# Another order of one loop body on four engines: a two-stage transformer block whose six layers run as 51 software-pipelined bodies

## The chip, the cores and the metric

One core of one Trainium2 chip runs the kernel. The metric is device microseconds (us) of one execution; lower is better. The engines are named PE (TensorE: matmuls and transposes; PEld is its weight load), ACT (ScalarE), DVE (VectorE), POOL (GpSimd) and SP (which issues the DMAs).

## The reference

The input x is 8 sequences of 256 tokens with 128 features. Two stages follow each other, each inside `x = x + layernorm(stage(layernorm(x)))`. The first is one attention layer with 16 heads of 8. The second, which the change touches, is six layers, each cut here to what matters:

```python
def attn_layer(x, Wqkv, qs, ksc, Wo):            # 16 heads of 64, window of 32 tokens and the one before
    q, k, v = split(x @ Wqkv)                     # 128 -> 3 * 1024
    q, k = l2norm(q) * qs, l2norm(k) * ksc
    q = q * cos * scale + rotate_half(q) * sin * scale
    k = k * cos / scale + rotate_half(k) * sin / scale
    return local_attention(q, k, v) @ Wo          # softmax(8 * q k^T + mask) v
def ffn_layer(x, g, bln, W1, b1, W2, b2):         # layernorm, 128 -> 2 * 341, a * gelu(gate), 341 -> 128
for i in range(6):
    x = attn_layer(shift_tokens(x), ...) + x
    x = ffn_layer(shift_tokens(x), ...) + x
```

`shift_tokens` moves the second half of the features one token back.

## The kernel before

The first stage (`build_global`) takes about the first 360 us and is not touched. `build_layers` runs the second stage as a pipeline over n = layer * 8 + sequence, 48 in all. In body n of the loop, sequence n is in part F (projection and rotation), n-1 in part A (attention), n-2 in part C (output projection, residual, mean and variance) and n-3 in part E (feed-forward). So there are 51 bodies, of which 45 (n = 3 to 47) hold all four parts; the first and last three hold some.

Each engine has its own copy of the body, a function `step` that calls small functions in an order written out by hand. An engine works through its own list strictly in that order; between engines there are only semaphores: each small function waits for counts and adds to its own. What a body costs is therefore set by the four lists and by which list has to stand still for which other.

What the small functions do, with the line by which the profile knows them:

- F. POOL `prepare` (L856 to L859) splits x into a high and a low part for exact products (two casts, two subtractions), once `values(a, 3)` of the body has read the old split. PE `raw(u)`, u = 0 to 7 (L1290 to L1292): three matmuls make one 128x512 tile of q and k in one of two PSUM banks, so `raw(u)` waits until tile u-2 was read. ACT `square(u)` (L939) and DVE `rotate(u)` (L1128, waits for `square(u)`) read it. DVE `sum_squares(u)` (L1132, u = 0, 2, 4, 6, two tiles each) and `roots` (L1141 to L106) make the inverse norms. POOL `add_turned(u)` (L875, L876) adds the two rotated halves; `rotate(u)` needs `add_turned(u-4)`. PE `values(j)` (L1304 to L1306) makes v; j = 0, 1 at the end of the body, j = 2, 3 at the start of the next. ACT `copy_values(j)` (L955) takes it out of PSUM; j = 0 waits for the last `weigh_values`.
- A. POOL `apply_norms(u)` (L884); PE `transpose_qk(u)` (L1316), two banks, and ACT `copy_qk(u)` (L948); PE `scores(pair)` (L1333, L1339) for two of four groups of heads, after four (later all eight) `copy_qk`; DVE `center(g)` (L1153, L1154) subtracts the row maximum; ACT `probs(g)` (L960) is Exp; PE `transpose_probs(g)` (L1347), ACT `copy_pT(g)` (L965), PE `weigh_values(g)` (L1361), DVE `take_o(g)` (L1162, L1163).
- C. PE `transpose_o(k)` (L1372), ACT `copy_oT(k)` (L978), PE `project_out(half)` (L1382), DVE `add_attention` (L1168), ACT `align` (L1002, L1003), PE `means` (L1390), DVE `deviate` (L1173), ACT `square_dev` (L1008), PE `variances` (L1397). The variance goes through the same `roots`.
- E. ACT `diagonals` (L983), PE `spread_root` (L1403), DVE `norm_x` (L1178, L1179), PE `hidden(j)` (L1415, L1416), j = 0, 1, 2 in two PSUM banks, ACT `gelu(j)` (L1015), DVE `gate(j)` (L1183), PE `ffn_out` (L1421), DVE `add_ffn` (L1188). `hidden(2)` waits for `gate(0)`.

ACT needs a different table for Gelu than for Exp. Copy and Square run with either. So each full body has two table loads (ACT_TABLE_LOAD), one ahead of `gelu(0)` (shown under L1015) and one ahead of `probs(0)` (under L960). They are not written in the kernel; they are put there when it is built.

In the first body of a layer ACT also rounds the last three parts of the next weights (`split_high`, L996) and POOL takes the rest (`split_low`, L866), DVE scales the rotation table (L1113); in the last body of a layer the first three parts are split. SP moves v (three DMAs a body), loads the weights of the next layer, and waits only for semaphores.

Of the kernel before, what the change touches and what calls it, by code (L numbers as in the profile page):

```python
# [644 lines left out]
def build_layers(nc, x1, X, idf, idb, stage, w_loaded, w_qkv, qk_scale, w_o, ffn_par, w_1, w_2, rot, w_mask, out):  # L645
# [6 lines left out]
    with ctx:  # L652
# [181 lines left out]
        def _(pool):  # L834
# [55 lines left out]
            def step(n, b, F, A, C, E, first=None, following=None):  # L890
# [13 lines left out]
                if F:  # L904
                    add_turned(n, 0)
                    add_turned(n, 1)
                if A:
                    apply_norms(n-1, 5, F)
                    apply_norms(n-1, 6, F)
                if F:  # L910
                    add_turned(n, 2)
                    add_turned(n, 3)
                if A:
                    apply_norms(n-1, 7, F)
                if F:
                    add_turned(n, 4)
# [14 lines left out]
        def _(act):  # L931
# [85 lines left out]
            def step(n, b, F, A, C, E, first=None, following=None):  # L1017
# [5 lines left out]
                bt = (b + B - 2) % B  # L1023
                if A:
                    copy_values(a, 2)
                if C:
                    copy_oT(t, 0)
                    copy_oT(t, 1)
                    copy_oT(t, 2)
                    copy_oT(t, 3)  # L1030
                if F:
                    square(n, 0)
                    square(n, 1)
                if E:
                    diagonals(r, n)
# [3 lines left out]
                if F:  # L1039
                    square(n, 2)  # L1040
                if A:
                    copy_qk(a, 1)
                if F:
                    square(n, 3)
                if E:
                    gelu(r, 0)
                if A:
                    copy_qk(a, 2)
                if E:
                    gelu(r, 1)  # L1050
                if A:
                    copy_qk(a, 3)
                if E:
# [28 lines left out]
                if A:  # L1082
                    probs(a, 2)
                    probs(a, 3)
                    copy_pT(a, 2)
                    copy_pT(a, 3)
                if C:
                    square_dev(t)
                if F:
                    square(n, 7)  # L1090
                    copy_values(n, 0)
# [10 lines left out]
        def _(dve):  # L1102
# [88 lines left out]
            def step(n, b, F, A, C, E, first=None):  # L1191
# [9 lines left out]
                if F:  # L1201
                    rotate(n, 0)
                    rotate(n, 1)
# [4 lines left out]
                if C:  # L1208
                    add_attention(t, bt)
                if F:  # L1210
                    rotate(n, 2)
                if E:
                    gate(r, 0)
                if F:
                    sum_squares(n, 2)
# [11 lines left out]
                if F:  # L1227
                    sum_squares(n, 4)
                    rotate(n, 5)
                if A:  # L1230
                    take_o(a, 0)
                    center(a, 2)
                    center(a, 3)
                    take_o(a, 1)
                if F:
                    rotate(n, 6)
                if E:
                    add_ffn(r, br)
# [6 lines left out]
                if F:  # L1245
                    sum_squares(n, 6)
# [27 lines left out]
        def _(pe):  # L1274
# [149 lines left out]
            def step(n, b, F, A, C, E):  # L1424
# [4 lines left out]
                if C:  # L1429
                    transpose_o(t, 0)  # L1430
                    transpose_o(t, 1)
                if A:
                    values(a, l, 3)
                if C:
                    transpose_o(t, 2)
                    transpose_o(t, 3)
                    project_out(t, 0)
                if F:
                    raw(n, l, 0)
                    raw(n, l, 1)  # L1440
# [6 lines left out]
                if F:  # L1447
                    raw(n, l, 2)
                if A:
                    transpose_qk(a, 1, C)  # L1450
                if F:
                    raw(n, l, 3)
# [6 lines left out]
                if A:  # L1459
                    transpose_qk(a, 3, C)  # L1460
                if E:
                    hidden(r, 2, C)
                if A:
                    scores(a, 0)
                    transpose_qk(a, 4, C)
                if F:
                    raw(n, l, 4)
                if A:
                    transpose_qk(a, 5, C)
                if F:  # L1470
                    raw(n, l, 5)
                if C:
                    means(t, E)
                if A:
                    transpose_probs(a, 0)
                    transpose_qk(a, 6, C)
                    transpose_qk(a, 7, C)
                    transpose_probs(a, 1)
                if F:
                    raw(n, l, 6)  # L1480
# [4 lines left out]
                if E:  # L1485
                    ffn_out(r)
# [4 lines left out]
                if A:  # L1491
                    transpose_probs(a, 3)
                    weigh_values(a, 2)
                if F:
                    values(n, l, 0)
                if C:
# [127 lines left out]
```

## Time and profile before

| | |
|---|---|
| time, median of 3 runs | 2152.06 us (2150.28 to 2159.03) |
| time of the profiled execution | 2146.33 us |
| its span, first to last instruction | 2144.5 us |
| mean granted TensorE clock over the span | 0.944 |
| PE busy | 1825.7 us (85%) |
| DVE busy | 1649.2 us (77%) |
| ACT busy | 1312.1 us (61%) |
| POOL busy | 1111.5 us (52%) |

Between instructions of one engine, the time from start to start is what counts; the durations overlap a little, since the next one starts while the last one drains. A busy PE is not PE at its peak, because the ends of its matmuls are modelled.

### The profile page before, as it was taken

The page shows a single profiled execution, that of the slowest core. Times are in us where ns is not written, and L with a number is a line of the kernel's source. Part 1 is how long each engine was busy: PE and PEld are TensorE (multiplying, and loading weights), DVE is VectorE, ACT ScalarE, POOL GpSimd, SP SyncE. Part 2 cuts the span into 40 slices and gives each one's busy share as a digit, 9 for nine tenths or more (in the row PEclk, how much of TensorE's full clock was granted, in tenths as well). Part 3 has the DMA queues.
Part 4 walks back from the last instruction along what each step waited for, and adds up shares of the span by engine and source line. Part 5 has one row for each costly group of instructions (what it writes and reads, how often), then busy time and mean ns, then how long its engine had stood idle before and what let it go on. Part 6 is the DMA issues. An engine that isn't in the chain of part 4 may idle for free. (4 is left out here: it accounts for less than half of the span.)

```text
span 2144.5 us, 84773 instructions
## 1 busy us (share of the span) xinstructions
PE 1825.7 (85%) x33929; PEld 1442.9 (67%) x33929; DVE 1649.2 (77%) x3079; ACT 1312.1 (61%) x2485; POOL 1111.5 (52%) x1423
## 2 busy tenths in 40 slices
PE   4988860788998999999999999999999999999983
PEld 3555540567776777777777777777777777777762
DVE  6889874777787878787777878788778787878754
ACT  3667651356666666666666766666666666666651
POOL 3000001764667565666565766567665667565620
PEclk8688785799999999999999999999999999999997
DMA  2000001110101110102010111010210101010100
GB/s 66 13 20 29 29 33 42 48 37 19 35 18 35 60 44 17 35 17 74 28 35 17 35 57 46 17 35 21 70 40 23 35 17 45 28 35 17 35 19 20
DMA packets 27860, 72.25 MB, mean 34 GB/s; under 512 B 7139, under 2 KB 12686, under 8 KB 27022
## 3 DMA queue, kind: packets, MB, share of 16 engines
q1 hardware_dynamic: 25726, 70.29, 11.0%
q10 hardware_dynamic: 2064, 1.05, 0.2%
q8 instruction: 41, 0.67, 0.1%
q14 instruction: 29, 0.24, 0.0%
HBM read 21.22 MB, written 5.37 MB: 12 GB/s over the span
## 5 line engine op out<-in xcount | busy, mean ns | idle before, releaser
L1128 DVE TENSOR_TENSOR cs<-rawb,rots 128x1024 f32<-128x1024 f32 x384 | 462.7, 1216 | 158.0 <-ACT sq L939 158.0
L875 POOL TENSOR_TENSOR part<-cs 128x256 f32<-128x256 f32 x384 | 283.6, 739 | 467.4 <-DVE cs L1128 467.4
L884 POOL TENSOR_TENSOR part<-part,nrm 128x512 f32<-128x512 f32 x384 | 391.6, 1046 | 9.9 <-DVE nrm L106 2.9
L939 ACT ACTIVATE sq<-rawb 128x512 f32<-128x512 f32 x384 | 232.5, 605 | 158.1 <-PE rawb L1292 155.0
L876 POOL TENSOR_TENSOR part<-cs 128x256 f32<-128x256 f32 x384 | 281.4, 733 | 0.0
L1132 DVE TENSOR_REDUCE nrm<-sq 128x16 f32<-128x1024 f32 x192 | 232.5, 1211 | 33.7 <-ACT sq L939 33.7
L960 ACT ACTIVATE pr<-pr 128x512 f32<-128x512 f32 x192 | 121.0, 630 | 184.0 <-DVE pr L1154 183.5
L1316 PE MATMUL wide<-idf,part 128*128 128x128 f32 x1536 | 225.4, 275 | 1.8 <-POOL part L884 1.8
L1290 PE MATMUL rawb<-wh,xh 128*128 128x512 f32 x384 | 181.2, 472 | 49.3 <-POOL xl L859 30.2
L1316 PEld LDWEIGHTS wide<-idf,part 128*128 128x128 f32 x1536 | 181.8, 141 | 29.5 <-POOL part L884 2.3
L948 ACT ACTIVATE qT<-wide 128x512 f32<-128x512 f32 x192 | 115.0, 599 | 123.2 <-PE wide L1316 123.2
L1361 PE MATMUL wide<-V,pT 64*32 64x65 f32 x12288 | 166.5, 226 | 24.7 <-ACT kT L948 16.3
L1382 PE MATMUL tb<-OT,wo 128*128 128x256 f32 x768 | 182.4, 381 | 0.0
L1347 PE MATMUL scb<-idf,pr 128*128 128x128 f32 x768 | 126.4, 288 | 57.8 <-ACT pr L960 57.7
L1361 PEld LDWEIGHTS wide<-V,pT 64*32 64x32 f32 x12288 | 137.7, 106 | 54.2 <-issue 53.5
L955 ACT ACTIVATE V<-scb 128x512 f32<-128x512 f32 x192 | 114.9, 599 | 93.7 <-PE wide L1361 69.5
L1347 PEld LDWEIGHTS scb<-idf,pr 128*128 128x128 f32 x768 | 82.2, 142 | 119.9 <-ACT pr L960 118.7
L1153 DVE TENSOR_REDUCE mx<-scb 128x8 f32<-128x512 f32 x192 | 131.3, 684 | 37.3 <-PE scb L1339 37.2
L1382 PEld LDWEIGHTS tb<-OT,wo 128*128 128x128 f32 x768 | 142.9, 191 | 19.5
L1292 PE MATMUL rawb<-wh,xl 128*128 128x512 f32 x384 | 153.4, 400 | 0.0
L1291 PE MATMUL rawb<-wl,xh 128*128 128x512 f32 x384 | 153.0, 398 | 0.0
L1339 PE MATMUL scb<-kT,qT 64*32 64x64 f32 x12288 | 141.0, 224 | 9.0 <-issue 9.0
(211 smaller groups left out, 3959.0 us busy)
## 6 DMA issues: line engine op xcount, KB each, us to landing
V<-V SPq DMA_DIRECT2D x96, 390.0 KB, 4.0
stage<-w_qkv_dram SPq DMA_DIRECT2D x6, 1536.0 KB, 8.9
V<-V SPq DMA_DIRECT2D x48, 130.0 KB, 3.6
scratch<-g_osb SPq DMA_DIRECT2D x8, 512.0 KB, 2.8
wo<-w_o_dram SPq DMA_DIRECT2D x6, 512.0 KB, 9.0
w<-w_dram SPq DMA_DIRECT2D x6, 384.0 KB, 3.0
w<-w_dram SPq DMA_DIRECT2D x6, 192.0 KB, 2.9
g_oc<-scratch SPq DMA_DIRECT2D x32, 32.0 KB
```

Source lines behind the costliest of these rows:

```text
L875: nc.gpsimd.tensor_tensor(dst[:, :, 0, :], c[:, :, 0, :], s[:, :, 1, :], ALU.add)
L876: nc.gpsimd.tensor_tensor(dst[:, :, 1, :], c[:, :, 1, :], s[:, :, 0, :], ALU.add).then_inc(added, 1)
L884: nc.gpsimd.tensor_tensor(p3, p3, nrm[:, 2, UH * u:UH * u + UH].unsqueeze(2).to_broadcast([P, UH, HD]), ALU.mult).then_inc(scaled, 1)
L939: nc.scalar.activation(sq[:, u % RING, :], rawb[:, u % 2, :], ACT.Square).then_inc(squared, 1)
L1128: nc.vector.tensor_tensor(dst, src, tab, ALU.mult).then_inc(turned, 1)
L1132: nc.vector.tensor_reduce(nrm[:, 0, UH * u:UH * u + 2 * UH], sq[:, u % RING:u % RING + 2, :].rearrange("p k (h d) -> p (k h) d", d=HD), AX ...
L1290: mm(ps, x_hi, wh[:, cols], start=True, stop=False)
L1292: mm(ps, x_lo, wh[:, cols], start=False, stop=True).then_inc(raw_ready, 1)
L1316: last = nc.tensor.transpose(wide[:, u % 2, P * c:P * c + P], part[:, u, P * c:P * c + P], idf[:])
L1347: last = nc.tensor.transpose(scb[:, g % 2, P * u:P * u + P], pr[:, g % 2, P * u:P * u + P], idf[:])
L1361: last = mm(wide[q0:q0 + WIN, u // 4, VW * h:VW * h + VW], pT[k0:k0 + KW, g % 2, at // 2, p0:p0 + WIN], V[k0:k0 + KW, at // 2, GN * g + h, ...
L1382: last = mm(tb[:, 1, 0:T], wo[:, c, :], OT[:, c, :], start=c == 0, stop=c == QC - 1)
```

## The change

Only the four `step` functions of `build_layers` change, and in them only the order of the calls. No call is added, removed or given other arguments. The orders of a full body, where `first` and `following` bodies have their splits at the same places relative to `square_dev` and `copy_qk(4)` as before or nearly so:

POOL, before: prepare, apply_norms 0 to 4, add_turned 0, 1, apply_norms 5, 6, add_turned 2, 3, apply_norms 7, add_turned 4 to 7. After: prepare, apply_norms 0 to 6, add_turned 0, apply_norms 7, add_turned 1 to 7.

PE, after: values 2, transpose_o 0, values 3, transpose_o 1 to 3, project_out 0, raw 0, project_out 1, spread_root, transpose_qk 0, raw 1, transpose_qk 1, raw 2, hidden 0, transpose_qk 2, hidden 1, transpose_qk 3, raw 3, transpose_qk 4, hidden 2, scores 0, transpose_qk 5, raw 4, raw 5, transpose_qk 6, means, transpose_probs 0, transpose_qk 7, transpose_probs 1, ffn_out, weigh_values 0, scores 1, weigh_values 1, variances, raw 6, transpose_probs 2, raw 7, weigh_values 2, transpose_probs 3, values 0 (of n), weigh_values 3, values 1 (of n).

The diff, cut to its core:

```diff
 (POOL)
-                if F:
-                    add_turned(n, 0)
-                    add_turned(n, 1)
-                if A:
                     apply_norms(n-1, 5, F)
                     apply_norms(n-1, 6, F)
                 if F:
+                    add_turned(n, 0)
+                if A:
+                    apply_norms(n-1, 7, F)
+                if F:
+                    add_turned(n, 1)
...
 (ACT)
+                if C:
+                    copy_oT(t, 0)
                 if A:
                     copy_values(a, 2)
...
-                if F:
-                    square(n, 0)
-                    square(n, 1)
                 if E:
                     diagonals(r, n)
+                if F:
+                    square(n, 0)
                 if A:
                     copy_qk(a, 0)
                     copy_values(a, 3)
                 if F:
+                    square(n, 1)
+                if A:
+                    copy_qk(a, 1)
+                if E:
+                    gelu(r, 0)
+                if A:
+                    copy_qk(a, 2)
+                if F:
                     square(n, 2)
                 if A:
-                    copy_qk(a, 1)
+                    copy_qk(a, 3)
                 if F:
                     square(n, 3)
                 if E:
-                    gelu(r, 0)
-                if A:
-                    copy_qk(a, 2)
-                if E:
                     gelu(r, 1)
-                if A:
-                    copy_qk(a, 3)
-                if E:
                     gelu(r, 2)
                 if C:
                     align(t, bt)
                 if A:
                     copy_qk(a, 4)
-                if F:
-                    square(n, 4)
                 if later:
                     split_high(first, 3)
                 if A:
                     probs(a, 0)
+                if F:
+                    square(n, 4)
+                if A:
                     copy_qk(a, 5)
+                    probs(a, 1)
+                    copy_qk(a, 6)
+                    copy_pT(a, 0)
+                    copy_qk(a, 7)
                 if F:
                     square(n, 5)
                 if A:
-                    probs(a, 1)
-                    copy_pT(a, 0)
-                    copy_qk(a, 6)
-                    copy_qk(a, 7)
                     copy_pT(a, 1)
-                if F:
-                    square(n, 6)
+                if C:
+                    square_dev(t)
...
                 if A:
                     probs(a, 2)
+                if F:
+                    square(n, 6)
+                if A:
+                    copy_pT(a, 2)
                     probs(a, 3)
-                    copy_pT(a, 2)
+                if F:
+                    square(n, 7)
+                if A:
                     copy_pT(a, 3)
-                if C:
-                    square_dev(t)
-                if F:
-                    square(n, 7)
...
 (DVE)
                 if F:
                     rotate(n, 0)
+                if C:
+                    add_attention(t, bt)
+                if E:
+                    norm_x(r)
+                if F:
+                    sum_squares(n, 0)
                     rotate(n, 1)
                 if E:
-                    norm_x(r)
-                if F:
-                    sum_squares(n, 0)
-                if C:
-                    add_attention(t, bt)
+                    gate(r, 0)
                 if F:
                     rotate(n, 2)
-                if E:
-                    gate(r, 0)
-                if F:
-                    sum_squares(n, 2)
                     rotate(n, 3)
...
                 if F:
-                    sum_squares(n, 4)
+                    sum_squares(n, 2)
                     rotate(n, 5)
                 if A:
                     take_o(a, 0)
-                    center(a, 2)
-                    center(a, 3)
-                    take_o(a, 1)
-                if F:
-                    rotate(n, 6)
                 if E:
                     add_ffn(r, br)
                 if A:
+                    center(a, 2)
+                    take_o(a, 1)
+                    center(a, 3)
+                if F:
+                    rotate(n, 6)
+                if A:
                     take_o(a, 2)
...
                 if F:
+                    sum_squares(n, 4)
                     sum_squares(n, 6)
```

## Rows read from the trace of the kernel before

**Rows 1.** Busy time by stretch, 8 bodies: us, busy of each engine, PEclk, DMA

```profile
1360.00:1640.00 280.00, 258.13 (x5374) 210.26 (x5373) 223.27 (x370) 183.80 (x342) 179.32 (x230) 1.00 0.12 36
```

**Rows 2.** Waits of PE, 450 to 2090 us: total, times, longest

```profile
PE scb L1347 <- ACT pr L960: 56.5, 46, 1.8
```

**Rows 3.** Timeline of PE, one full body: start, duration, idle before and releaser

```profile
1243.06 0.45 PE L1304 MATMUL scb<-wh,xh 128*128 128x512 f32 x1
...
1245.14 0.39 PE L1306 MATMUL scb<-wh,xl 128*128 128x512 f32 x1
...
1248.79 0.47 PE L1290 MATMUL rawb<-wh,xh 128*128 128x512 f32 x1 [0.65 <-POOL xl L859]
...
1249.57 0.39 PE L1290 MATMUL rawb<-wh,xh 128*128 128x512 f32 x1
...
1250.26 1.89 PE L1382 MATMUL tb<-OT,wo 128*128 128x256 f32 x8
...
1254.70 0.59 PE L1415 MATMUL tb<-xn,w 128*128 128x256 f32 x2
1255.13 0.59 PE L1416 MATMUL tb<-xn,w 128*128 128x256 f32 x2
...
1257.98 0.70 PE L1415 MATMUL tb<-xn,w 128*128 128x256 f32 x2 [0.52 <-DVE hid L1183]
...
1264.76 0.66 PE L1347 MATMUL scb<-idf,pr 128*128 128x128 f32 x4 [1.15 <-ACT pr L960]
...
1271.06 1.56 PE L1421 MATMUL tb<-hid,w 128*128 128x256 f32 x6
...
1278.11 0.46 PE L1304 MATMUL scb<-wh,xh 128*128 128x512 f32 x1
```

**Rows 4.** Timeline of ACT, the same body

```profile
1255.64 1.28 ACT L1015 ACT_TABLE_LOAD   x1
...
1262.78 1.28 ACT L960 ACT_TABLE_LOAD   x1
1264.07 0.63 ACT L960 ACTIVATE pr<-pr 128x512 f32<-128x512 f32 x1
1264.61 0.58 ACT L948 ACTIVATE qT<-wide 128x512 f32<-128x512 f32 x1
1265.09 0.59 ACT L939 ACTIVATE sq<-rawb 128x512 f32<-128x512 f32 x1
```

**Rows 5.** Timeline of ACT, body 48, which has no part F

```profile
2060.30 1.28 ACT L1015 ACT_TABLE_LOAD   x1 [0.91 <-issue]
...
2066.62 1.28 ACT L960 ACT_TABLE_LOAD   x1
```

**Rows 6.** Timeline of PE, body 48

```profile
2059.63 0.59 PE L1416 MATMUL tb<-xn,w 128*128 128x256 f32 x2
```

**Rows 7.** Timeline of DVE, body 48

```profile
2066.08 0.69 DVE L1154 TENSOR_TENSOR pr<-scb,mx 128x512 f32<-128x512 f32 x1
```

**Rows 8.** Timeline of POOL, the body of rows 3

```profile
1245.92 0.39 POOL L856 CAST xh<-X 64x256 fp32r x1 [1.95 <-PE scb L1306]
...
1248.52 5.05 POOL L884 TENSOR_TENSOR part<-part,nrm 128x512 f32<-128x512 f32 x5
```

**Rows 9.** Timeline of DVE, the body of rows 3

```profile
1246.87 0.23 DVE L106 SCALAR_TENSOR_TENSOR nrm<-nrm 128x66 f32<-128x66 f32 x1
1250.57 2.35 DVE L1128 TENSOR_TENSOR cs<-rawb,rots 128x1024 f32<-128x1024 f32 x2 [3.47 <-ACT sq L939]
1252.84 0.41 DVE L1178 TENSOR_TENSOR t<-dev,tb 128x256 f32<-128x256 f32 x1
...
1270.44 0.69 DVE L1153 TENSOR_REDUCE mx<-scb 128x8 f32<-128x512 f32 x1 [0.58 <-PE scb L1339]
...
1275.07 0.47 DVE L1188 SCALAR_TENSOR_TENSOR X<-tb,fpar,X 128x256 f32 x1
...
1277.43 0.20 DVE L1162 RECIPROCAL rden<-wide 128x8 f32<-128x8 f32 x1
```

More of the change, by code:

```diff
@@ L915, in step @@
                 if F:
+                    add_turned(n, 1)
+                    add_turned(n, 2)
+                    add_turned(n, 3)
                     add_turned(n, 4)
@@ L1030, in step @@
                     copy_oT(t, 3)
+                if E:
+                    diagonals(r, n)
                 if F:
                     square(n, 0)
-                    square(n, 1)
-                if E:
-                    diagonals(r, n)
                 if A:
@@ L1207, in step @@
                     sum_squares(n, 0)
-                if C:
-                    add_attention(t, bt)
-                if F:
-                    rotate(n, 2)
+                    rotate(n, 1)
                 if E:
@@ L1214, in step @@
                 if F:
-                    sum_squares(n, 2)
+                    rotate(n, 2)
                     rotate(n, 3)
@@ L1434, in step @@
                 if C:
+                    transpose_o(t, 1)
                     transpose_o(t, 2)
@@ L1447, in step @@
                 if F:
-                    raw(n, l, 2)
+                    raw(n, l, 1)
                 if A:
@@ L1451, in step @@
                 if F:
-                    raw(n, l, 3)
+                    raw(n, l, 2)
                 if E:
@@ L1460, in step @@
                     transpose_qk(a, 3, C)
+                if F:
+                    raw(n, l, 3)
+                if A:
+                    transpose_qk(a, 4, C)
                 if E:
@@ L1464, in step @@
                     scores(a, 0)
-                    transpose_qk(a, 4, C)
+                    transpose_qk(a, 5, C)
                 if F:
                     raw(n, l, 4)
+                    raw(n, l, 5)
                 if A:
-                    transpose_qk(a, 5, C)
-                if F:
-                    raw(n, l, 5)
+                    transpose_qk(a, 6, C)
                 if C:
@@ L1475, in step @@
                     transpose_probs(a, 0)
-                    transpose_qk(a, 6, C)
                     transpose_qk(a, 7, C)
                     transpose_probs(a, 1)
-                if F:
-                    raw(n, l, 6)
+                if E:
+                    ffn_out(r)
                 if A:
@@ L1484, in step @@
                     weigh_values(a, 1)
-                if E:
-                    ffn_out(r)
+                if C:
+                    variances(t, E)
+                if F:
+                    raw(n, l, 6)
                 if A:
@@ L1491, in step @@
                 if A:
+                    weigh_values(a, 2)
                     transpose_probs(a, 3)
-                    weigh_values(a, 2)
                 if F:
                     values(n, l, 0)
-                if C:
-                    variances(t, E)
                 if A:
```

14 lines of the change are left out of this document (4 added, 10 removed).

## The prediction

> **What bounds the kernel now.** I read the busy shares by stretch first, then the waits of PE, then one full body on each engine. In the middle layers PE counts as busy for 258.13 of 280 us at a granted clock of 1.00, the higher of its two levels, DVE for 223 [rows 1]: no single engine is the limit, so the lists' waits on each other are. A full body runs from one `values(2)` to the next in 1278.11 - 1243.06 = 35.05 us [rows 3]. I call its start 0 and count in us from there. PE shows three larger holes that the new order moves: ahead of `raw(0)` at 5.73 (idle 0.65, waiting for the split of x), ahead of `hidden(2)` at 14.92 (0.52, waiting for `gate(0)`) and ahead of `transpose_probs(0)` at 21.70 (1.15, waiting for Exp). The last one returns in every body: 46 times, 56.5 us in all [rows 2, 3]. In its body the ACT list goes `square(4)`, table load at 19.72, Exp at 21.01 [rows 4], though the scores had been centred a while before; the load stands in the chain.
>
> **When a table load starts** decides most of this case, so I look for it. In the middle body the Gelu load starts at 1255.64, while the `hidden(0)` that Gelu waits for ends at 1255.13 + 0.59 = 1255.72: the load did not wait for it [rows 3, 4]. In body 48 the Exp load starts at 2066.62, and the subtraction that Exp waits for ends at 2066.08 + 0.69 = 2066.77: again earlier [rows 5, 7]. But the Gelu load of body 48 starts at 2060.30, behind 0.91 of idling, just after `hidden(0)` ends at 2059.63 + 0.59 = 2060.22 [rows 5, 6]: there it did wait. Body 48 is written out singly, not in a loop. I take it that loads run ahead of their wait, except Gelu's in the bodies written singly (two of the 45: the last of layer 0 and the first of layer 5).
>
> **The change, part by part.** No instruction comes or goes, no DMA moves, so the sum is the new length of a body. I lay the four new lists against each other with start-to-start times of the old body: rotate 2.27 / 2 = 1.13 and `sum_squares` likewise, gate and `add_ffn` 0.4, a copy or square on ACT 0.48, Exp 0.54, a load with its Exp 0.63 + 1.29, a `raw` tile 0.78 (0.69 right behind another) [rows 3, 4, 9].
>
> *Split of x.* One `transpose_o` now stands behind `values(3)`, so `values(3)` starts and ends 0.40 earlier: the old one ended at 1245.14 + 0.39, or 2.47; the new one at 2.08. From there to `raw(0)` the old body needed 1248.79 - 1245.53 = 3.26 (POOL starts 0.39 after, then four passes) [rows 3, 8]. New `raw(0)`: 2.08 + 3.26 = 5.34. `project_out(0)`, in front of it, ends at 5.41, because `transpose_o(3)` waits for `copy_oT(1)` until 3.28 (0.55 of new idling, covered by the split). I take 5.41, a gain of 0.32. Without that cover it would cost the 0.55.
>
> *Front half on PE.* From `raw(0)` to `hidden(0)` the old body took 1254.70 - 1248.79 = 5.91 with four `raw` tiles; the new one has three: 5.91 - 0.69 = 5.22 [rows 3]. `hidden(0)` starts at 10.63 instead of 11.64. Behind it come, unlike before, `raw(3)` and `transpose_qk(4)` between `hidden(1)` and `hidden(2)`: `hidden` 0, 1 and the transposes behind each 2.57 (the old 1257.98 - 1254.70 = 3.28, less the hole and the restart, 0.7), `raw(3)` 0.78, a group of transposes 0.36, `hidden(2)` 2 * 0.43 = 0.86: 4.57 [rows 3]. So `scores(0)` starts at 15.20, if nothing is late. Is it? ACT ends `copy_qk(1)` at about 10.95; the load, no longer waiting for `hidden(0)`, runs to 12.23; Gelu 12.25 to 12.72; `gate(0)` ends at 13.35, and `hidden(2)` wants it at 14.34: that hole closes. `rotate(1)`, now behind `add_attention`, `norm_x` and `sum_squares(0)`, ends at 12.95, `raw(3)` wants it at 13.20. `copy_qk(3)` ends at 14.18, `scores(0)` wants it at 15.20. DVE does `rotate(2)` (from 13.74, when `square(2)` is done), `rotate(3)` and two gates, ends at 16.84, and `scores(0)` ends at 16.86: `center(0)` starts at 16.88.
>
> *Exp and its load.* `align` and `copy_qk(4)` keep ACT to 17.06; then the load, now ahead of `square(4)`, runs from 17.08 to 18.36. `center(0)` is done at 16.88 + 1.40 = 18.28 (reduction 0.69, subtraction 0.69 [rows 7, 9]). Exp starts at 18.38 instead of 21.01 and is through at 19.01; PE arrives at `transpose_probs(0)` at 19.46, so the 1.15 hole is gone. The load's 1.28 is now hidden behind the centring; were it not, it would cost about 1.24 (below).
>
> The Trainium skill says otherwise of a load's price: in "ScalarE: Activation LUTs", section "What ACT_TABLE_LOAD costs", a switch of sets is 1283 ns plus 1380 ns of drain, 2.66 us. By that, Gelu and Exp would both start 1.38 later than here, and the body would come out near the third rival below. The trace shows only the load: Exp begins 1264.07 - 1262.78 = 1.29 after the load's start [rows 4], so I go by the row.
>
> *Middle.* ACT then runs without a gap: Exp(0) 0.54, `square(4)`, `copy_qk(5)` 0.48 each, Exp(1) from 19.88 to 20.51; `transpose_probs(1)` at 20.57, 0.45; `ffn_out` (1.56 less the overlap [rows 3]), moved ahead of `weigh_values(0)`, 21.02 to 22.52; `weigh_values(0)` to 23.30; `scores(1)` until 24.96, its old end being 1270.44, or 27.38. DVE meanwhile: `center(1)` to 19.54, `rotate(4)`, `deviate`, `sum_squares(2)` to 22.15, a wait for `square(5)` until 22.46, `rotate(5)`, `take_o(0)`, `add_ffn` (moved up here, 0.4) to 24.82. It is ready 0.1 before `scores(1)` ends. `center(2)` starts at 24.96, 2.42 earlier than before.
>
> *Tail.* From `center(2)` to `take_o(3)` the old body took 1277.43 - 1270.44 = 6.99, with `add_ffn` in it; the new list is the same set less 0.4: 6.60. DVE is busy throughout. `take_o(3)` starts at 31.56 (old 34.37). The last `weigh_values` is ready for it at 31.55. The next `values(2)` follows 1278.11 - 1277.43 = 0.68 later [rows 3, 9], or at 32.29 by way of PE: the new body is 32.3.
>
> *What else is moved.* `sum_squares(4)` now stands behind `take_o(3)`, and `roots` ends 1.13 later: 1246.87 + 0.23 was 4.04, now 5.17. It fills part of the 3.47 that DVE idled ahead of `rotate(0)` [rows 9]. `apply_norms(0)` then starts at 5.2 (old 5.46 [rows 8]) and is wanted by `transpose_qk(0)` at 8.36; the diagonals end at 5.9 and are wanted at 7.92. Both costs are nothing as long as these 2 us of slack last. Three more `apply_norms` (5.05 / 5 = 1.01 each) ahead of `add_turned` put `add_turned(0)` at 13.7, wanted by `rotate(4)` at 19.54: nothing. `split_high(3)` delays Exp by 0.6 in five bodies, as before. V's DMAs start after `copy_values(3)`, at 10 instead of 11, and nothing is queued on SP in front of them. Splits of the weights on POOL sit in front of `add_turned(5)` and end about 28, before `rotate(6)`'s half is due.
>
> **Sum.** 35.05 - 32.3 = 2.75 a body. The new lists have six short waits on PE of 0.1 to 0.2 (at `transpose_qk(7)`, the transposes and the last `weigh_values`), each of which can start a matmul later than I count (the first `hidden(2)` after its hole takes 0.1 more than an undisturbed one, 0.70 against 0.59 [rows 3]). For these I give back an estimated 0.2: 2.55 a body, 45 bodies: 115 us. The partial bodies are left at nothing: `sum_squares(4)` costs body 0 about 1.1, the others may win as much. Against the profiled execution of 2146.33 us that makes 2031; the median of the runs shown is 5.7 higher, so I say 2037. Bounds: without the slip 2.75 * 45 = 124, or 2028, and 2015 if the partial bodies win too; with three times the slip 2.15 * 45 = 97, or 2055.
>
> **The rivals.** *One load waits* (chance 0.08). If Exp's load waited for `center(0)`, Exp would start at 18.30 + 1.29 = 19.6, `square(4)`, `rotate(4)` and `square(5)` 1.24 later, and `center(2)` too: body 33.5, 1.55 * 45 = 70, time 2082. If Gelu's alone did, `center(0)` comes 0.7 later: 2055. For it: row 2060.30 [rows 5, 6]. Against it: the two other loads [rows 3 to 5, 7].
>
> *Both loads wait, or each is followed by a drain* (0.08). Gelu at 13.03, squares 2 and 3 behind it, `center(0)` at 17.58, Exp at 20.30, `rotate(4)` at 21.46, `center(2)` at 26.9: body 34.2, 0.85 * 45 = 38, plus 3 for first bodies: 2110.
>
> *No gain* (0.06). The back half, from `center(0)` to `take_o(3)`, keeps DVE busy for 15.1 of 15.5 us, so a wait that I don't see there goes straight into the body. With 2.5 of such waits, say if `sum_squares` and rotates ran that much slower beside POOL's adds, the change is nothing: 2152. Against it: rotates ran in the same company before.
>
> *Slower* (0.08). `roots` is the one thing moved towards its user. If `root_ready` came x later than 5.17, then from x = 2.0 on, `spread_root`, `norm_x`, `hidden(0)` and all behind it move with it, and beyond x = 4.75 the body is longer than before; at x = 5.3 it is 35.6, 2177. Against it: nothing in `roots` waits for another engine but `square(7)` and the variances, both done at the body's start.
>
> **Chances.** Forecast 0.70, with its own range of 2015 to 2055; rivals as given. To reach 8 in 10 the range takes in the single waiting load: 2014 to 2085. A change of 0.5% (11 us, 0.24 a body) is about what can be told from none here. Faster 0.70 + 0.08 + 0.08 = 0.86, same 0.06, slower 0.08.
>
> **What would show it.** Body length 32.3 to 32.7; no wait of `transpose_probs(0)` for Exp and none of `hidden(2)` for `gate(0)`; the Exp load beginning before `center(0)` ends and Exp within 0.1 of both; DVE without gaps from `center(2)` to `take_o(3)`. A load that starts after its semaphore, a wait of `rotate(4)` for `square(4)` above 0.3, or a wait ahead of `spread_root` would make the prediction wrong.

## The result, and the profile after

The changed kernel takes 2035.89 us (median of 4 runs, 2033.77 to 2040.01) against 2151.63 for the kernel before (4 runs): a ratio of 0.9458, 95% interval 0.9432 to 0.9484. The forecast was 2037. The profiled execution takes 2035.74 us, its span 2034.0, with a mean granted clock of 0.932.

Busy time by stretch, about eight bodies in the middle layers, one of them a first body of a layer; the row answers to [rows 1], where the stretch holds one first body too:

```profile
1360.00:1617.00 257.00, 252.12 (x5358) 206.16 (x5357) 232.64 (x363) 182.90 (x337) 177.64 (x226) 1.00 0.13 39
```

About eight bodies now take 257 us instead of 280, at the same granted clock of 1.00, and PE is busy for 252.12 of them. Waits of PE, 450 to 1975 us, to hold against [rows 2]:

```profile
PE wide L1375 <- ACT OT L976: 11.6, 46, 0.3
...
PE scb L1350 <- ACT pr L958: 0.8, 1, 0.8
```

The wait for Exp, 46 times and 56.5 us in all before, is left once, and that of `hidden(2)` for `gate(0)` is gone. What remains in every body is 0.25 ahead of `transpose_o(3)`. One full body on PE (n = 26; L1307 is `values`, L1293 `raw`, L1418 `hidden`, L1336 the mask of `scores`, L1350 `transpose_probs`, L1424 `ffn_out`), to hold against [rows 3]:

```profile
1225.86 0.46 PE L1307 MATMUL scb<-wh,xh 128*128 128x512 f32 x1
...
1231.06 0.58 PE L1293 MATMUL rawb<-wh,xh 128*128 128x512 f32 x1
...
1236.38 0.60 PE L1418 MATMUL tb<-xn,w 128*128 128x256 f32 x2
...
1241.08 0.41 PE L1336 MATMUL scb<-wmask,idb 64*32 64x512 bf16 x8
...
1245.44 0.60 PE L1350 MATMUL scb<-idf,pr 128*128 128x128 f32 x4
...
1246.99 1.46 PE L1424 MATMUL tb<-hid,w 128*128 128x256 f32 x6
...
1249.15 0.41 PE L1336 MATMUL scb<-wmask,idb 64*32 64x512 bf16 x8
...
1258.08 0.45 PE L1307 MATMUL scb<-wh,xh 128*128 128x512 f32 x1
```

ACT and DVE in the same body, to hold against [rows 4, 9]:

```profile
1236.83 1.28 ACT L1013 ACT_TABLE_LOAD   x1
...
1243.03 1.28 ACT L958 ACT_TABLE_LOAD   x1
1244.32 0.63 ACT L958 ACTIVATE pr<-pr 128x512 f32<-128x512 f32 x1
1244.86 0.58 ACT L937 ACTIVATE sq<-rawb 128x512 f32<-128x512 f32 x1
```

```profile
1231.49 0.23 DVE L106 SCALAR_TENSOR_TENSOR nrm<-nrm 128x66 f32<-128x66 f32 x1
...
1234.97 1.19 DVE L1182 TENSOR_SCALAR xn<-t,fpar 128x256 f32<-128x256 f32 x1
...
1242.82 0.69 DVE L1156 TENSOR_REDUCE mx<-scb 128x8 f32<-128x512 f32 x1
...
1248.42 1.22 DVE L1131 TENSOR_TENSOR cs<-rawb,rots 128x1024 f32<-128x1024 f32 x1 [0.27 <-ACT sq L937]
...
1250.79 0.69 DVE L1156 TENSOR_REDUCE mx<-scb 128x8 f32<-128x512 f32 x1
...
1257.39 0.20 DVE L1165 RECIPROCAL rden<-wide 128x8 f32<-128x8 f32 x1
```

Counted from `values(2)`, the walk of the prediction and this body:

| start of | predicted | measured |
|---|---|---|
| raw(0) / hidden(0) | 5.41 / 10.63 | 5.20 / 10.52 |
| Gelu / scores(0) | 12.25 / 15.20 | 12.27 / 15.22 |
| center(0) / Exp's load / Exp | 16.88 / 17.08 / 18.38 | 16.96 / 17.17 / 18.46 |
| transpose_probs(0) / ffn_out | 19.46 / 21.02 | 19.58 / 21.13 |
| scores(1) / center(2) | 23.30 / 24.96 | 23.29 / 24.93 |
| take_o(3) / the next values(2) | 31.56 / 32.3 | 31.53 / 32.22 |
| end of roots | 5.17 | 5.86 |

The first body of a layer is another matter. Body n = 24, whose `values(2)` starts at 1159.18, on DVE, PE and ACT:

```profile
1166.05 0.66 DVE L1116 TENSOR_TENSOR rots<-rotb,qks 128x256 f32<-128x256 f32 x1 [0.90 <-DVE nrm L106]
1166.94 0.97 DVE L1116 TENSOR_TENSOR rots<-rotb,qks 128x256 f32<-128x256 f32 x1 [0.22 <-DVE rots L1116]
1168.21 1.22 DVE L1131 TENSOR_TENSOR cs<-rawb,rots 128x1024 f32<-128x1024 f32 x1 [0.30 <-DVE rots L1116]
```

```profile
1171.11 0.67 PE L1418 MATMUL tb<-xn,w 128*128 128x256 f32 x2 [0.59 <-DVE xn L1182]
```

```profile
1177.82 0.63 ACT L994 ACTIVATE wh<-stage 128x512 fp32r<-128x512 f32 x1
1178.47 1.28 ACT L958 ACT_TABLE_LOAD   x1
1179.77 0.63 ACT L958 ACTIVATE pr<-pr 128x512 f32<-128x512 f32 x1
```

`rotate(0)` starts at 9.03 in it, `hidden(0)` at 11.93 after a wait for `norm_x`, and Exp at 20.59, 2.13 later than in body 26.

**Where the 110.5 us between the two spans lie.** I count from one start of POOL's `prepare` (L856) to the next, so that "body n" below is that stretch.

The end from prepare(47) on holds one full body (47) and the last three.

| stretch | before | after | difference |
|---|---|---|---|
| up to prepare(0), code that is the same | 371.50 | 375.56 | +4.06 |
| bodies 0 to 2 | 94.60 | 95.52 | +0.92 |
| bodies 3 to 7 | 178.24 | 164.66 | -13.58 |
| first body of layer 1 (n = 8) | 39.98 | 39.17 | -0.81 |
| four more first bodies (16, 24, 32, 40) | 143.05 | 137.60 | -5.45 |
| 34 other bodies up to n = 46 | | | -91.94, or -2.70 each |
| from prepare(47) on | 126.68 | 122.98 | -3.70 |

### The profile page after: what moved, and what is told of

Read it like the earlier page. It is cut to its first block and busy times, and to the rows that moved or that the text cites. A ratio compares the mean times of both kernels' runs of the same rounds, so it can differ in the third digit from the quotient of the medians.

```text
span 2034.0 us, 84784 instructions
## 1 busy us (share of the span) xinstructions
PE 1819.3 (89%) x33929; PEld 1438.5 (71%) x33929; DVE 1718.7 (85%) x3079; ACT 1316.7 (65%) x2485; POOL 1108.5 (54%) x1423
## 5 line engine op out<-in xcount | busy, mean ns | idle before, releaser
L1319 PE MATMUL wide<-idf,part 128*128 128x128 f32 x1536 | 234.7, 276 | 4.5 <-ACT qT L946 2.7
L1293 PE MATMUL rawb<-wh,xh 128*128 128x512 f32 x384 | 186.2, 485 | 20.2 <-POOL wl L866 11.4
L1342 PEld LDWEIGHTS scb<-kT,qT 64*32 64x32 f32 x12288 | 139.4, 105 | 11.1 <-issue 6.9
L976 ACT ACTIVATE OT<-wide 128x512 f32<-128x512 f32 x192 | 109.6, 596 | 48.0 <-PE wide L1375 46.1
```

Source lines behind the costliest of these rows:

```text
L1293: mm(ps, x_hi, wh[:, cols], start=True, stop=False)
L1319: last = nc.tensor.transpose(wide[:, u % 2, P * c:P * c + P], part[:, u, P * c:P * c + P], idf[:])
L1342: last = mm(scb[m0:m0 + WIN, g % 2, KW * at:KW * at + KW], qT[r0:r0 + HD, c, WIN * u:WIN * u + WIN], kT[r0:r0 + HD, c, WIN * u:WIN * u + K ...
```

## The experiments

Kernels 1 to 11 are edits of the changed kernel. The table gives the time, the ratio to the kernel before on the same chip, the mean length of bodies 17 to 23 (from prepare(17) to prepare(24), by seven), the length of first body 24, and where Exp starts in body 20, counted from its `values(2)`. Lengths and starts are of one profiled execution of each kernel.

| kernel | us | ratio, 95% | body | first body | Exp |
|---|---|---|---|---|---|
| before | 2151.63 | 1 | 35.00 | 35.72 | 21.08 |
| changed | 2035.89 | 0.9458 (0.9432-0.9484) | 32.30 | 34.42 | 18.64 |
| 1 Exp's load waits | 2094.66 | 0.9733 (0.9677-0.9790) | 33.59 | 35.05 | 19.92 |
| 2 sum_squares(4) early | 2083.46 | 0.9695 (0.9631-0.9759) | 33.37 | 34.39 | 18.57 |
| 3 square(4) first | 2087.23 | 0.9700 (0.9661-0.9739) | 33.57 | 34.91 | 20.41 |
| 4 values(3) late | 2041.73 | 0.9501 (0.9465-0.9536) | 32.60 | 34.37 | 18.91 |
| 5 front half old | 2103.57 | 0.9769 (0.9738-0.9800) | 33.97 | 35.53 | 20.27 |
| 6 back half old | 2114.74 | 0.9835 (0.9804-0.9866) | 33.97 | 36.34 | 20.04 |
| 7 Gelu's load waits | 2055.05 | 0.9570 (0.9545-0.9594) | 32.82 | 34.66 | 19.16 |
| 8 transpose_qk(4) late | 2060.84 | 0.9556 (0.9516-0.9597) | 32.85 | 34.79 | 19.20 |
| 9 first bodies mended | 2025.43 | 0.9420 (0.9391-0.9450) | 32.30 | 32.59 | 18.65 |
| 10 the same, POOL waits | 2024.60 | 0.9415 (0.9385-0.9444) | 32.24 | 32.35 | 18.48 |
| 11 values(3) earlier still | 2036.02 | 0.9478 (0.9454-0.9503) | 32.48 | 33.03 | 18.73 |
| 12 changed, again | 2039.21 | 0.9481 (0.9456-0.9507) | 32.33 | 34.29 | 18.68 |

**1. Exp's load behind its wait.**

```diff
 def probs(a, g):
-    act.wait_ge(centered, a * NG + g + 1)
+    if g == 0:
+        wait_apart(act, cleared, centered, a * NG + 1)   # a wait of its own, ahead of the load
+    else:
+        act.wait_ge(centered, a * NG + g + 1)
```

> The Exp table load of every body now stands behind the wait for center(0), where the changed kernel starts it ahead of that wait; nothing else is edited. Theory (Exp sits in the chain that sets the body's length, and the 1.28 us load is hidden only because it overlaps the centring): Exp starts 1.2 us later in the body (19.7 instead of 18.46), transpose_probs(0) waits for it again, rotate(4) behind square(4) too, and a body goes from 32.32 to about 33.5 us: 45 bodies, some 50 to 56 us, 2086 to 2092. Rival (the body is bound by the amount of work of DVE and PE, and the place of the load doesn't matter): within 0.2 us a body, under 10 us in all. Five first bodies of a layer, whose Exp already comes late by split_high(3), lose less or nothing under the theory.

ACT in body 20:

```profile
1070.27 1.28 ACT L961 ACT_TABLE_LOAD   x1 [1.30 <-DVE pr L1160]
1071.56 0.63 ACT L961 ACTIVATE pr<-pr 128x512 f32<-128x512 f32 x1
```

ACT now idles 1.30 ahead of the load, for the very subtraction that Exp needs. Exp comes 1.28 later and the body is 1.29 longer. The theory holds, and the time lies 2.7 above the upper end given; the rival, under 10 us, is out.

**2. sum_squares(4) back in the middle.**

```diff
                 sum_squares(n, 2)
+                sum_squares(n, 4)
                 rotate(n, 5)
...
-                sum_squares(n, 4)
                 sum_squares(n, 6)
```

> sum_squares(4) alone goes back between sum_squares(2) and rotate(5), its place in the kernel before. Theory (DVE has no gap in the back half, so 1.1 us more in it lengthens the body one for one, while the late roots are covered by slack in a normal body): body 33.3 to 33.5 us, root_ready some 1.1 us earlier in the body with no use made of it; 45 bodies, +40 to +50 us, 2076 to 2086. The first bodies of a layer, where the late roots were seen to delay norm_x and hidden(0), lose less, about 0.5. Rival (late roots stand in the chain of every body): the earlier roots pay the 1.1 back, the normal body stays within 0.3 of 32.32, and the time within 15 us.

DVE in body 20: the reduction (1.22) stands ahead of `rotate(5)`, which follows without a gap.

```profile
1074.49 1.22 DVE L1135 TENSOR_REDUCE nrm<-sq 128x16 f32<-128x1024 f32 x1 [0.27 <-ACT sq L937]
1075.62 1.22 DVE L1131 TENSOR_TENSOR cs<-rawb,rots 128x1024 f32<-128x1024 f32 x1
```

Exp stays (18.57) and the body grows by 1.07: in the back half DVE's own work sets the length. The time, 2083.46, lies in the 2076 to 2086 expected. The first body does not grow at all (34.39 against 34.42): there the earlier `roots` pays the 1.1 back. That is the late `roots` on the path, in these bodies and only there.

**3. square(4) ahead of Exp's load, as before.** In ACT's list `square(n, 4)` moves from behind `probs(a, 0)` to ahead of it.

> square(4) alone goes back ahead of Exp's table load, as in the kernel before. Theory (ACT is what makes Exp late there: copy_qk(4), then 0.48 for the square, which also waits for rotate's half, then load and Exp): the square runs when its tile is rotated, behind center(0) and center(1) on DVE or earlier, the load starts 0.5 to 2.5 us later than at 17.17, and Exp's delay passes to transpose_probs(0) and center(2): body 32.8 to 34.8 us, +20 to +110 us. The nearest row, the kernel before, had Exp 3.1 us behind the end of center(0)'s first reduction; by that I expect +1.6, 2105. Rival (Exp has slack, transpose_probs(0) starts 1.1 us after Exp): 0 to 0.1 a body, under 5 us.

```profile
1072.47 0.60 ACT L937 ACTIVATE sq<-rawb 128x512 f32<-128x512 f32 x1 [1.15 <-PE rawb L1294]
1073.09 1.28 ACT L958 ACT_TABLE_LOAD   x1
1074.38 0.63 ACT L958 ACTIVATE pr<-pr 128x512 f32<-128x512 f32 x1
```

The square waits 1.15 for `raw(4)`, which PE makes after `scores(0)`, and the load stands behind it. Exp comes 1.77 later. The body grows by 1.27, less than the 1.6 expected, and the time is 2087, not 2105: from Exp to `center(2)` it takes 5.99 here and 6.48 in the changed kernel, as the square is already done when Exp ends.

**4. values(3) behind transpose_o(1), as before.** Only this one call of PE moves.

> values(3) alone goes back behind transpose_o(1), as in the kernel before. Theory (the split of x by POOL sets raw(0), and starts when values' ... sums of x are done): raw(0) starts at 5.5 to 5.6 instead of 5.20 in the body, and everything behind it moves by that: body +0.3, 45 bodies, +10 to +16 us, 2046 to 2052. Rival (project_out, which ends at 5.2 to 5.4 either way, sets raw(0)): within 0.1 a body, within 4 us.

```profile
1034.91 0.47 PE L1293 MATMUL rawb<-wh,xh 128*128 128x512 f32 x1 [0.36 <-POOL xl L859]
```

`raw(0)` waits for the split of x again and starts at 5.77 instead of 5.33; of these 0.44 the body grows by 0.30. From prepare(3) to prepare(47) that makes 1452.64 instead of 1439.94 us, 12.7 more, within the 10 to 16 expected. The median, 5.8 above that of the changed kernel, misses the 2046 to 2052 given. In the profiled execution prepare(3) came 6.1 earlier, in a part that the edit hardly touches (on its spread, see the last section).

**5 and 6. One half of the change at a time.** In 5, PE up to `scores(0)`, ACT up to `copy_qk(4)` and DVE up to the gates have the old order; in 6 everything behind these points. POOL's list and `sum_squares` stay new in both.

> The front half alone in the order of before: PE up to scores(0) (values(3) behind transpose_o(1), raw(1) and raw(3) one place up, transpose_qk(4) behind scores(0)), ACT up to copy_qk(4), DVE up to the gates; sum_squares and everything from scores(0) on stay in the new order. Theory (of the 2.7 us that a body gained, the front half gave what center(0) came earlier: 18.2 in the body of before, 16.9 now, on top of which Exp follows center(0) at once): center(0) at 18.2 to 18.5, all behind it later by that, body 33.6 to 33.9, 45 bodies, +57 to +72 us, 2093 to 2108. Rival (DVE's work from center(0) on binds, and with sum_squares(2) gone from the front the old order has become as good): under 0.4 a body, under 18 us.

> The back half alone in the order of before: PE from scores(0) on (ffn_out behind weigh_values(1), variances behind values(0)), ACT from square(4) on (ahead of Exp's load again), DVE with add_ffn behind rotate(6) and center(3) ahead of take_o(1); the front half and sum_squares stay new. Theory (the square ahead of the load costs 1.28, as it did alone, since raw(4), for which it waits, comes after scores(0); the earlier add_ffn is worth 0.2 to 0.4 more): body 33.6 to 34.0, +58 to +75 us, 2094 to 2111. Rival (the other moves of the back half were needed to make room, or undo part of it: raw(4) is one place further up here, so the square waits less): 32.6 to 33.4, +15 to +50 us.

Both bodies are 33.97, 1.67 longer than the new one and 1.03 shorter than the old. So neither half alone, on top of POOL's new list and the new `sum_squares`, gives much over a third of the gain. The time of 5 lies in its range, that of 6 is 3.7 above the upper end given. Of 5 my reason was wrong, although the size was about right: `center(0)` started at 17.80 in body 20, only 0.66 later than the 17.14 of the changed kernel in the same body, and Exp 1.63 later. ACT shows why:

```profile
1076.96 0.60 ACT L946 ACTIVATE qT<-wide 128x512 f32<-128x512 f32 x1 [1.03 <-PE wide L1319]
1077.58 1.28 ACT L958 ACT_TABLE_LOAD   x1
```

`copy_qk(4)` waits 1.03 for its transposes, which stand behind `scores(0)` in the old list, and the load stands behind `copy_qk(4)`. In 6 Exp came 1.40 later by `square(4)`, and DVE waited again in the middle (body 20):

```profile
1074.00 0.21 DVE L1161 RECIPROCAL rden<-wide 128x8 f32<-128x8 f32 x1 [1.28 <-PE wide L1359]
...
1075.51 0.69 DVE L1152 TENSOR_REDUCE mx<-scb 128x8 f32<-128x512 f32 x1 [0.58 <-PE scb L1337]
```

**8. transpose_qk(4) alone behind scores(0)**, to test what 5 showed.

```diff
                 raw(n, l, 3)
-                transpose_qk(a, 4, C)
                 hidden(r, 2, C)
                 scores(a, 0)
+                transpose_qk(a, 4, C)
```

> transpose_qk(4) alone goes back behind scores(0), its place in the kernel before; everything else is the changed kernel. With the whole front half in the old order Exp came 1.6 later in the body, though center(0) came only 0.8 later: copy_qk(4) waited 1.03 for its transposes and stood ahead of the load. Theory (what the front half is worth lies mostly in copy_qk(4) being through before the load): scores(0) starts 0.1 to 0.3 earlier, copy_qk(4) and the load behind it 0.7 to 1.0 later, Exp as much, body 32.9 to 33.3, 45 bodies, +27 to +45 us, 2063 to 2083. Rival (the front half is worth what scores(0) came earlier, no matter what ACT does then): scores(0) a little earlier or the same, body 32.0 to 32.4, 2023 to 2042.

```profile
1059.34 0.60 ACT L946 ACTIVATE qT<-wide 128x512 f32<-128x512 f32 x1 [1.00 <-PE wide L1319]
1059.95 1.28 ACT L958 ACT_TABLE_LOAD   x1
1061.25 0.63 ACT L958 ACTIVATE pr<-pr 128x512 f32<-128x512 f32 x1
```

`scores(0)` starts at 14.98 in body 20, 0.41 earlier, and yet the body is 0.55 longer, as Exp is 0.56 later. The theory has the direction and the wait right; its sizes (Exp 0.7 to 1.0 later, body 32.9 to 33.3, 2063 us or more) are all a little too large. The rival, which wanted a body of 32.0 to 32.4 and at most 2042 us, is out.

**7. Gelu's load behind its wait**, made as in 1.

> In every body Gelu's table load now stands behind the wait for hidden(0), as Exp's did behind its wait in the earlier kernel; nothing else is edited. Theory (the load then starts when hidden(0) ends, at 11.4 in the body instead of 10.97, and Gelu, gate(0), hidden(2) and scores(0) follow; the two singly written bodies, whose load already waits, are 0.4 to 0.5 longer than their neighbours): body 32.7 to 32.9, +18 to +27 us, 2054 to 2063. Rival (hidden(2) has slack for gate(0), 1 us by my walk): 0 to 0.1 a body, under 5 us.

```profile
1045.74 1.28 ACT L1016 ACT_TABLE_LOAD   x1 [0.78 <-issue]
1047.04 0.47 ACT L1016 ACTIVATE gl<-tb,fpar 128x256 f32<-128x256 f32 x1
```

The row has the same mark, idle and "issue", as the one load of [rows 5] that waited. Body +0.52, Exp +0.52, and the time lies in the 2054 to 2063 expected; body 7, where the load waits in every kernel, is 32.69 in the changed one and 32.79 here.

**9 and 10. The first bodies.**

```diff
 (DVE)
                 scale_rotation(first, 0)
-                scale_rotation(first, 1)
                 rotate(n, 0)
...
                 gate(r, 0)
+                scale_rotation(first, 1)
                 rotate(n, 2)
 (ACT)
                 copy_oT(t, 3)
+                split_high(first, 3)
                 diagonals(r, n)
...
-                split_high(first, 3)
                 probs(a, 0)
 (POOL, in 10 only: apply_norms(3) of a body with part E)
+                pool.wait_ge(xn_ready, a - 1)
```

> Aimed at the first body of each layer, which takes 34.42 us in the changed kernel where the others take 32.3. Two steps that only these bodies have are moved: the second scale_rotation of DVE from ahead of rotate(0) to behind gate(0), just ahead of rotate(2), the first one that uses it; and split_high(3) of ACT from ahead of Exp's load to behind copy_oT(3), where ACT idles before the diagonals. Theory (rotate(0), norm_x and hidden(0) are late there because roots now ends late and two scalings follow it, and the split then puts 0.65 more ahead of Exp): rotate(0) comes 0.8 to 0.9 earlier, hidden(0) some 0.6 to 0.9, Exp 1.2 to 1.5; first bodies 32.9 to 33.2, 5 of them, 6 to 8 us in all: 2028 to 2030 against 2036. Rival (the late roots alone hold these bodies, or the split delays the diagonals in its new place by as much): less than 0.5 a body, under 3 us.

> The same two moves, and POOL waits ahead of apply_norms(3) until norm_x has run. Theory (norm_x's second step takes 1.19 us instead of 0.41 because it runs beside POOL's seven products): it takes 0.4 to 0.5 in every body with norm_x in it; normal bodies keep their length within 0.1, as xn was ready 0.2 before hidden(0) wanted it; the first bodies gain up to 0.6 more; 0 to 4 us below the kernel with the two moves alone. Rival (the step is long for another reason): its median stays near 1.19, and the wait costs apply_norms(3) up to 1 us, with nothing gained.

Body 24 of kernel 9, whose `values(2)` starts at 1152.55, on DVE and ACT:

```profile
1159.41 0.66 DVE L1116 TENSOR_TENSOR rots<-rotb,qks 128x256 f32<-128x256 f32 x1 [0.90 <-DVE nrm L106]
1160.38 1.23 DVE L1131 TENSOR_TENSOR cs<-rawb,rots 128x1024 f32<-128x1024 f32 x1 [0.30 <-DVE rots L1116]
```

```profile
1169.99 1.28 ACT L958 ACT_TABLE_LOAD   x1
1171.29 0.63 ACT L958 ACTIVATE pr<-pr 128x512 f32<-128x512 f32 x1
```

`rotate(0)` starts at 7.83 instead of 9.03 and Exp at 18.74 instead of 20.59. The first body is 1.83 shorter and only 0.29 longer than its neighbours; the theory (32.9 to 33.2) was on the small side. Over the five first bodies the pattern differs between the profiled executions of 9 and 10 by up to 0.5 either way. In 10, `norm_x`'s second step (groups of instructions of the changed kernel, then of kernel 10: times run, busy us, mean ns) is short again:

```profile
L1182 DVE TENSOR_SCALAR xn<-t,fpar 128x256 f32<-128x256 f32 x48 | 53.1, 1105 | 1.7
```

```profile
L1184 DVE TENSOR_SCALAR xn<-t,fpar 128x256 f32<-128x256 f32 x48 | 19.9, 415 | 1.7
```

That it takes 1.19 only beside POOL's products is thereby shown. Without the stretch, and with POOL's wait in exchange, the body is 0.06 shorter and the times of 9 and 10 can't be told apart. Against the kernel before, 9 and 10 have the lowest ratios of all; their intervals lie below that of kernel 12, but overlap with the first comparison of the changed kernel.

**11 and 12. values(3) earlier still.** On top of 10, `values(3)` goes ahead of `transpose_o(0)`, and `copy_oT(1)` ahead of `copy_values(2)`. Kernel 12 is the changed kernel, unedited, in the same group.

> On top of the two moves for the first bodies and POOL's wait: values(3) also ahead of transpose_o(0) (a place earlier than in the changed kernel, whose move gave 0.3), and copy_oT(1) of ACT ahead of copy_values(2), so that transpose_o(3) waits 0.25 less for it. Theory (raw(0) is set by the split of x, which starts when values(3) is done, and by project_out(0) nearly at the same time, so both have to move): raw(0) 0.1 to 0.2 earlier in the body, normal bodies 32.05 to 32.15 instead of 32.25, 4 to 9 us under the kernel without it: 0.3% to 0.4%. Rival (values(3) now waits for copy_values(1) on ACT, or transpose_o(2) for copy_oT(0), as much as was won): 0 a body. Against the unedited kernel of the same group: 0.993 to 0.996 under the rival, 0.989 to 0.993 under the theory.

> The changed kernel itself, unedited, beside the kernels of this group on one chip: ratio to the kernel before 0.943 to 0.949, as in its first comparison, with normal bodies of 32.3 us. Both theories expect the same of it; it is the measure for the kernel that follows.

Theory and rival both failed: the body is 32.48, 0.24 longer than in 10, and the time can't be told from that of 12, so that what the first bodies had won is lost again. On ACT in body 20:

```profile
1033.62 1.08 ACT L978 ACTIVATE OT<-wide 128x512 f32<-128x512 f32 x2 [1.50 <-PE wide L1378]
```

The copies of the transposed output now wait 1.50 for the first transpose; `project_out(0)` starts at 3.93 (3.69 in body 23 of kernel 10) and `raw(0)` behind it. `values(3)` one place later costs 0.30, one place earlier, with the copy moved too, 0.24. The two edits of 11 were not run apart, so which of them costs it is open.

## Why the prediction was right

**The load in the chain.** The step that decided the case was that a load runs ahead of the semaphore that its function waits for, and only ACT's own list holds it up. It does: in body 26 it starts at 1243.03, 0.52 ahead of the start of the subtraction that Exp waits for. Experiment 1 puts the price of the opposite at 1.29 a body (rival: 1.2) and 7 that of Gelu's at 0.52, in all 2055.05 us. That the rival said 2055 for it is chance: its 0.7 a body, summed as for the other load, comes to 2060. The Trainium skill, "ScalarE: Activation LUTs", section "What ACT_TABLE_LOAD costs", has 1283 ns for the load plus 1380 ns of drain. The trace agrees with the load (1.28) and shows no drain: Exp follows 1.29 after the load's start. (The prediction says that with the drain the body would come out near its third rival; it means the second, both loads.)

**What the gain is made of.** The table of the experiments has a column that I had not thought of as the main quantity. Where an edit moves Exp and leaves the list behind it as it is, the body follows nearly one for one: 1.28 and 1.29, 1.63 and 1.67, 0.52 and 0.52, 0.56 and 0.55, 0.27 and 0.30, in experiments 1, 5, 7, 8 and 4. From Exp to `center(2)` it takes 6.47 to 6.49 in all five and in the changed kernel (body 20). Where the edit also changes what lies behind Exp, it doesn't: 1.77 and 1.27 in 3 (above), 1.40 and 1.67 in 6, where the stretch from `center(2)` to the next `values(2)` is 7.67 instead of 7.29, and in 2 the body grows with Exp in its place. From before to after Exp came 2.44 earlier, of 2.70. Three things held it up in the old list one behind the other: `copy_qk(4)` behind transposes that stood behind `scores(0)`, `square(4)` behind `raw(4)`, and the load behind both. ACT in body 20 of the kernel before, where `center(0)` was done at 1086.56:

```profile
1085.66 0.60 ACT L948 ACTIVATE qT<-wide 128x512 f32<-128x512 f32 x1 [1.03 <-PE wide L1316]
1086.43 0.60 ACT L939 ACTIVATE sq<-rawb 128x512 f32<-128x512 f32 x1 [0.17 <-PE rawb L1292]
1087.05 1.28 ACT L960 ACT_TABLE_LOAD   x1
```

Take out one of them and the next one holds (5, 6), which is why the parts, undone singly, sum to more than the whole. The rest of the gain lies behind Exp: from `center(2)` to the next `values(2)` the body takes 7.29 instead of 7.67, without `add_ffn`, and from Exp to `center(2)` 6.48 instead of 6.33. With `sum_squares(4)` left in it, DVE's back half would have been 1.07 longer (2).

**The split of x** gave 0.30 by 4, where 0.32 was predicted, but that is in part chance: the predicted 0.32 is how much earlier `raw(0)` starts, and it starts 0.4 to 0.5 earlier (0.44 by 4, 5.33 against 5.79 from before to after in body 20), of which only 0.30 reaches the body. The wait of `transpose_o(3)`, put at 0.55, measured 0.25.

**The slip** was the term with the wrong reason, and that the sum is so close is luck. I took 2.75 a body by the walk and gave back 0.2 for short waits on PE. The normal bodies gained 2.70, so the slip in them is 0.05. What was given away went elsewhere: the five first bodies gained 0.8 to 1.5 instead of 2.75, some 7 to 8 us. Bodies 3 to 46 come to 2.54 on average, by an error that made up for another. The start, in unchanged code, took 4.06 more. So between the two profiled executions lie 110.5 us where the sum had 115; the medians lie 115.7 apart because the profiled execution of the kernel before was 5.3 under its median and that of the changed kernel at its own.

**The first bodies** were mis-sized. I had written that `split_high(3)` delays Exp by 0.6 there "as before" and that the late `roots` costs nothing while 2 us of slack last. In body 24 the two scalings, with the idling around them, take from 5.98 to 9.03, and that slack is gone. It is the loss that the rival "slower" spoke of, a late front half, in 5 bodies of 51, but by another route: `roots` itself ended only 0.8 later than I had it, well under the rival's 2.0, and the scalings between it and `rotate(0)` in DVE's list used up the rest. Against their neighbours they cost 2.1 where before they cost 0.7 (35.72 against 35.00). Experiment 2 shows the part of `roots` (the 1.1 came back), 9 takes out 1.83 of the 2.1.

**`roots` in the others** ended at 5.86, not 5.17. I had moved its steps at their old durations. They now coincide with POOL's two subtractions for the split (body 26, DVE and POOL) and grow: L102 from a mean of 195 ns to 619, L100 from 225 to 532. That the one causes the other is seen in this coincidence and wasn't tested. In the normal bodies the slack covered it.

```profile
1229.47 0.54 DVE L100 TENSOR_TENSOR nrm<-nrm 128x66 f32<-128x66 f32 x1
1230.04 0.63 DVE L102 TENSOR_SCALAR nrm<-nrm 128x66 f32<-128x66 f32 x1
```

```profile
1229.27 0.65 POOL L858 TENSOR_TENSOR xl<-X,xh 64x256 fp32r<-64x256 f32 x1 [0.15 <-POOL xh L857]
1229.98 0.64 POOL L859 TENSOR_TENSOR xl<-X,xh 64x256 fp32r<-64x256 f32 x1
```

**Left at nothing:** the partial bodies. Bodies 0 to 2 lost 0.92; the end from prepare(47) on won 3.70, about one full body's gain and 1 us more.

## What to carry to other kernels

Look for an instruction whose start the later work follows, and list everything that stands ahead of it in its own engine's list: each of these is a wait that it inherits, and a table load inherits them too. Freeing one of several shows only a part of the gain until the last is freed, so measure the whole and undo it part by part, and compare where that one instruction starts with what the body gains. Where a rare variant of a body puts extra steps in front of a slack, price the slack in that variant too.

## What the hardware showed besides

- Some of DVE's steps from SBUF to SBUF stretch beside POOL's: `norm_x`'s second step takes 1.19 us while POOL runs its seven products (1.01 each from start to start) and 0.41 when POOL waits for it (10). The rotations, of which an operand lies in PSUM, stay at 1.22 in the same company, and so does `sum_squares` (1.22), which works from SBUF to SBUF. The Trainium skill, "SBUF — State Buffer", section "SBUF: two separate sides", says that certain DVE instructions and a GpSimd instruction take a shared pair of ports as a lock for a whole instruction, and the later one waits. The trace agrees for `norm_x`: the step ends 0.15 after the end of the product of POOL that it meets, both in the normal bodies, where it starts with that product and takes 1.19, and in first bodies such as 24, where it starts 0.36 into it and takes 0.83.
- The time of an execution goes with its mean granted clock: the four of kernel 2 took 2071.04, 2081.63, 2085.28 and 2096.77 us at 0.939, 0.931, 0.926 and 0.918. Granted clock in 40 slices of the span, tenths, for the changed kernel:

```profile
PEclk8797775599999999999999999999999999999987
```

The slices below 0.9 lie among the first eight, up to 407 us, which hold the first stage and the start of body 0, and at the end. The other thirteen profiled executions look alike. In the same code everywhere, the start of prepare(0) ranges from 370.5 to 382.3 us over the fourteen, and it goes with the mean granted clock up to there: 0.76 or 0.77 in the four that start by 372.2 us, 0.72 or 0.73 in the six from 376.0 on. I therefore put the 4.06 us that the start took more in the changed kernel (0.74 against 0.77) down to the clock and not to the change.
